# Order of the work on all engines in the attention stages of a fused two-block transformer kernel

## The edit

Each engine's step is now a list of small calls, and the order of these calls is new on all engines, for plain and for rotary stages. Plain and rotary stages have different orders of the bank fills, and the wait before a fill is found from that order. Of the copies out of PSUM, in plain stages VectorE now has keys 2 and queries 0 (before: keys 2 and 3), and the first half of the attention result, and ScalarE has queries 1, keys 3 and the second half; in rotary stages VectorE takes the second half of the attention result. Plain scores are issued in two parts, and the first transposes of the probabilities stand before the scores. On GpSimd in the rotary stages the second normalization of b-1 stands at the start of step b, and two sums of rotated queries and keys stand before the first normalization. The statistics of the context rows (VectorE) and their inverse roots (GpSimd), which were made in the gated MLP stage and at its end over 64 columns at once, are made in the second stage, one column a step. The last steps of a stage run through the same lists, with what has no sequence left out.

The diff, cut to its core, in this order: the fills, GpSimd, ScalarE, VectorE, TensorE. The old orders stand in the kernel above; the new small calls not shown (`turned`, `attended`, `norm`, `sums`, ...) each call the function of the kernel of that kind when the sequence exists, and do nothing otherwise.

```diff
 QK = 4
 SLOTS = 4
 FLEX = 4
-FILLS = ("T0", "T1", "Q0", "T2", "T3", "Q1", "V0", "Q2", "O0", "O1", "Q3", "V1", "TURN", "OUT")
-
-
-def flex(name, par):
-
-    return 4 + (len(FILLS) * par + FILLS.index(name)) % FLEX
+OUT_LAG = 1
+PLAIN_FILLS = ("T0", "T1", "Q0", "Q1", "T2", "T3", "V0", "Q2", "O0", "O1", "Q3", "V1", "OUT", "TURN")
+ROTARY_FILLS = ("T0", "T1", "Q0", "T2", "T3", "V0", "Q1", "Q2", "O0", "O1", "Q3", "V1", "TURN", "OUT")
+
+
+def fill_before(fills, name, back):
+
+    at = fills.index(name) - back
+    return fills[at % len(fills)], -(at // len(fills))
...
+                def context_spread(st, b, slot):
+                    if st["cross"] and not st["rot"] and off(st, b, 0):
+                        inv_std("ctx", b + 1, c_mean_var[:, bass.ds(b, 1), 1], at_b(c_rstd, b))
+
+                def spread(st, b, slot):
+                    late = off(st, b, -OUT_LAG - 1)
                     if late:
                         new_inv_std(*late)
+
...
+                def plain_step(b, slot):
+                    now = (st, b, slot)
+                    bias(*now)
+                    first_spread(*now)
+                    spread(*now)
+                    norm(*now, 0)
+                    norm(*now, 1)
+                    lower(*now)
+                    context_spread(*now)
+
                 def rotary_step(b, slot):
...
+                    now = (st, b, slot)
+                    before = earlier(*now, 1)
+                    if before:
+                        norm(*before, 1)
+                        bias(*before)
+                    spread(*now)
+                    sums(*now, 0)
+                    sums(*now, 1)
+                    norm(*now, 0)
+                    sums(*now, 2)
+                    sums(*now, 3)
+                    lower(*now)
 
                 over(pool, rotary_step if st["rot"] else plain_step)
...
@@ -461,8 +505,6 @@
                 over(pool, step)
                 new_inv_std(st, NB - 2)
                 new_inv_std(st, NB - 1)
-                if st["gated"]:
-                    inv_std("ctx", NB, c_mean_var[:, :, 1], c_rstd[:, :])
 
...
+                def plain_step(b, slot):
+                    now = (st, b, slot)
+                    turned(*now, 0)
+                    weights(*now)
+                    exp(*now, 0)
+                    qk(*now, 1)
+                    exp(*now, 1)
+                    values(*now, 0)
+                    exp(*now, 2)
+                    attended(*now, 1)
+                    exp(*now, 3)
+                    qk(*now, 3)
+                    values(*now, 1)
+                    feed(*now)
+
                 def rotary_step(b, slot):
...
+                    now = (st, b, slot)
+                    turned(*now, 0)
+                    turned(*now, 1)
+                    exp(*now, 0)
+                    turned(*now, 2)
+                    turned(*now, 3)
+                    values(*now, 0)
+                    exp(*now, 1)
+                    attended(*now, 0)
+                    exp(*now, 2)
+                    exp(*now, 3)
+                    feed(*now)
+                    values(*now, 1)
 
...
-                    dve.wait_ge(*((rstd_ready["ctx"], 1) if st["cnorm"] else (ld_c, DMA_INC)))
+                    dve.wait_ge(*((rstd_ready["ctx"], NB) if st["cnorm"] else (ld_c, DMA_INC)))
...
+                def context(st, b):
+                    if st["cross"] and not st["rot"] and off(st, b, 0):
+                        return [("ctx", seq(c, b), seq(c_mean_var, b), b + 1)]
+                    return []
+
+                def finish(st, b, slot):
+
+                    late = off(st, b, -OUT_LAG - 1)
                     if late:
...
+                        add_product(*late, flex(st, slot - 1, "OUT"))
+                        result_statistics(*late, *context(st, b))
...
+                def plain_step(b, slot):
+                    now = (st, b, slot)
+                    before = earlier(*now, 1)
+                    if before:
+                        inverse(*before, 1)
+                    first_statistics(*now)
+                    finish(*now)
+                    peaks(*now, 0)
+                    turned(*now, 1)
+                    keys(*now, 0)
+                    peaks(*now, 1)
+                    turned(*now, 2)
+                    peaks(*now, 2)
+                    turned(*now, 3)
+                    center(*now)
+                    keys(*now, 2)
+                    attended(*now, 0)
+                    inverse(*now, 0)
+                    peaks(*now, 3)
+                    weights(*now)
+
                 def rotary_step(b, slot):
...
+                    now = (st, b, slot)
+                    before = earlier(*now, 1)
+                    if before:
+                        inverse(*before, 1)
+                    finish(*now)
+                    peaks(*now, 0)
+                    peaks(*now, 1)
+                    products(*now, 0)
+                    peaks(*now, 2)
+                    peaks(*now, 3)
+                    center(*now)
+                    products(*now, 1)
+                    inverse(*now, 0)
+                    products(*now, 2)
+                    attended(*now, 1)
+                    products(*now, 3)
 
...
-                    context = [("ctx", seq(c, b), seq(c_mean_var, b), b + 1)] if st["gated"] else []
                     if off(st, b, -2):
                         add_product(*off(st, b, -2), 5 + par)
-                        result_statistics(*off(st, b, -2), *context)
-                    else:
-                        statistics(*context)
+                        result_statistics(*off(st, b, -2))
                     gated(b, par)
...
+                def free(st, b, slot, name):
+
+                    done, back = None, 0
+                    while not done:
+                        back += FLEX
+                        other, k = fill_before(st["fills"], name, back)
+                        if isinstance(b, int) and b - k < 0 and not st["prev"]:
+                            return
+                        done = emptied(st, b - k, other) if not isinstance(b, int) or b >= k else (
+                            emptied(st["prev"], NB + b - k, other))
+                    wait(pe, *done)
+
...
+                def plain_step(b, slot):
+                    now = (st, b, slot)
+                    turned(*now, 0)
+                    scored(*now, 0)
+                    scored(*now, 1)
+                    turned(*now, 1)
+                    qk(*now, 0)
+                    qk(*now, 1)
+                    turned(*now, 2)
+                    turned(*now, 3)
+                    values(*now, 0)
+                    qk(*now, 2)
+                    attended(*now, 0)
+                    attended(*now, 1)
+                    qk(*now, 3)
+                    values(*now, 1)
+                    finish(*now)
+                    feed(*now)
+
+                def rotary_step(b, slot):
+                    now = (st, b, slot)
+                    turned(*now, 0)
+                    scored(*now, 0)
+                    scored(*now, 1)
+                    turned(*now, 1)
+                    qk(*now, 0)
+                    turned(*now, 2)
+                    turned(*now, 3)
+                    values(*now, 0)
+                    qk(*now, 1)
+                    qk(*now, 2)
+                    attended(*now, 0)
+                    attended(*now, 1)
+                    qk(*now, 3)
+                    values(*now, 1)
+                    feed(*now)
+                    finish(*now)
+
+                over(pe, rotary_step if st["rot"] else plain_step)
+                run_out(st, rotary_step if st["rot"] else plain_step)
```

More of the change, by code:

```diff
@@ L280, in over, with run_out @@
                 step(b, b % SLOTS)
+        def run_out(st, step):
+            if not st["next"]:
+                for b in range(NB, NB + 3):
+                    step(b, b % SLOTS)
         block = ctx.enter_context(nc.Block())
@@ L415, in attention, with bias @@
                                 rotated(st, st, half, half, 0, i)
[L417 to L420, removed]
+                def bias(st, b, slot):
+                    if off(st, b, 0):
+                        add_bias(st, b)
+                def context_spread(st, b, slot):
+                    if st["cross"] and not st["rot"] and off(st, b, 0):
+                        inv_std("ctx", b + 1, c_mean_var[:, bass.ds(b, 1), 1], at_b(c_rstd, b))
@@ L427, in plain_step, with sums, lower @@
+                def sums(st, b, slot, i):
+                    pair = off(st, b, 2 - slot % 2)
+                    if pair:
+                        rotated(pair[0], st, b + 2, slot % 2, (slot + 2 - slot % 2) % SLOTS, i)
+                def lower(st, b, slot):
+                    fed = off(st, b, 4)
                     if fed:
                         input_lower(*fed, slot)
-                def rotary_step(b, slot):
[L431 to L446, removed]
```

(82 more changed lines are left out.)

241 lines of the change are left out of this document (76 added, 165 removed).

## The program it belongs to

```python
def block0(x, t, context):
    h = ada_ln(x, t, n1_w, n1_b);  x = attn(h, h, q1, k1, v1, o1_w, o1_b, 16) + x
    h = ada_ln(x, t, n2_w, n2_b);  x = attn(h, context, q2, k2, v2, o2_w, o2_b, 16) + x
    h = ada_ln(x, t, n3_w, n3_b);  a, gate = split(h @ ff_w1 + ff_b1)
    return a * gelu(gate) @ ff_w2 + ff_b2 + x

def attn(x, ctx, Wq, Wk, Wv, Wo, bo, heads):      # block1: q and k go through rope() first
    sim = einsum('bihd,bjhd->bhij', q, k) * 64 ** -0.5
    return einsum('bhij,bjhd->bihd', softmax(sim), v).reshape(b, n, 1024) @ Wo + bo

def block1(x, cond, context):
    h = adaln(x, cond, ln1);       x = attn_rope(h, h, sa_wq, sa_wkv, sa_wo, sa_bo) + x
    h = adaln(x, cond, ln1)
    ctx_n = ln(context, ca_lnc_w, ca_lnc_b)        # statistics of the context rows
    x = attn_rope(h, ctx_n, ca_wq, ca_wkv, ca_wo, ca_bo) + x
    h = adaln(x, cond, ln2);       return gelu(h @ ff_w1 + ff_b1) @ ff_w2 + ff_b2 + x
```

## The kernel as it stood

| | |
|---|---|
| time, median of 3 runs | 3696.7 us (3696.5 to 3697.67) |
| profiled execution | 3695.94 us, span 3694.1 us |
| TensorE busy | 3513.0 us (95%) |
| ScalarE busy | 2717.3 us (74%) |
| VectorE busy | 2541.2 us (69%) |
| GpSimd busy | 2117.2 us (57%) |
| DMA | 23.16 MB, 6 GB/s over the span |

### One profiled run, no edit

The page is one execution under the profiler, slowest core; times in us unless marked ns, Lnnn a source line. Parts: engine busy times, 40 slices in busy tenths (PEclk is TensorE's granted clock), DMA queues, the critical chain, the costliest instruction groups (busy, mean ns, idle before and its releaser), DMA issues.

```text
span 3694.1 us, 118896 instructions
## 1 busy us (share of the span) xinstructions
PE 3513.0 (95%) x39445; PEld 3225.7 (87%) x39445; DVE 2541.2 (69%) x6880; ACT 2717.3 (74%) x11281; POOL 2117.2 (57%) x2184
## 2 busy tenths in 40 slices
PE   7999999999999999999889999999999999999989
PEld 6999999989999999989878888888888888888889
DVE  5777777776666666669867776777667666766632
ACT  5777677777777777765467777777788888888877
POOL 3444444444444444433477777777777777777732
PEclk9999999999999999999999999999999999999999
DMA  6000000000000000000000000000000000000001
GB/s 139 0 0 0 0 0 0 0 17 2 0 0 0 0 0 0 0 23 0 17 2 0 0 0 0 0 0 0 1 2 0 0 0 0 0 0 0 1 13 34
DMA packets 33096, 23.16 MB, mean 6 GB/s; under 512 B 13087, under 2 KB 29535, under 8 KB 32991
## 3 DMA queue, kind: packets, MB, share of 16 engines
q1 hardware_dynamic: 32991, 21.81, 2.4%
HBM read 17.61 MB, written 4.19 MB: 6 GB/s over the span
## 4 chain that ended last, share of the span: by engine, by line
PE 62%; ACT 11%; POOL 10%; DVE 8%; issue 8%; DVEq 1%; ACTq 0%; POOLq 0%
PE bank L1026 10%; PE bank L1049 10%; PE bank L970 8%; PE bank L1016 7%; ACT probs L536 7%; PE bank L1003 7%; PE bank L972 6%; PE bank L971 6%; POOL kT L401 4%; PE bank L1039 4%; DVE rot_mul L807 3%; POOL probs L383 3%; POOL qT L401 2%; ACT v L526 2%; PE bank L1160 2%
## 5 line engine op out<-in xcount | busy, mean ns | idle before, releaser
L383 POOL TENSOR_TENSOR probs<-probs,inv_sum 128x1024 f32<-128x1024 f32 (+1 forms) x512 | 943.9, 1844 | 1033.9 <-DVE inv_sum L774 1033.9
L536 ACT ACTIVATE probs<-bank,neg_max 128x128 f32<-128x128 f32 (+1 forms) x4096 | 1490.6, 430 | 5.6 <-DVE neg_max L767 5.5
L536 ACT ACTIVATION_READ_ACCUMULATOR probs<-bank,neg_max 128x1 f32 x4096 | 1121.3, 274 | 0.0
L545 ACT ACTIVATE probsT<-bank 120x512 f32<-120x512 f32 (+1 forms) x640 | 357.9, 610 | 740.1 <-PE bank L1026 740.1
L807 DVE TENSOR_TENSOR rot_mul<-bank,turns 128x512 f32<-128x512 f32 (+1 forms) x1024 | 642.9, 669 | 338.3 <-POOL qT L401 261.8
L767 DVE TENSOR_REDUCE neg_max<-bank 128x4 f32<-128x512 f32 (+1 forms) x1024 | 649.5, 666 | 135.1 <-PE bank L1016 133.7
L1026 PE MATMUL bank<-ident,probs 128*128 128x128 f32 (+1 forms) x4096 | 544.0, 276 | 1.7 <-POOL probs L383 1.7
L1049 PE MATMUL bank<-w_o,oT 128*128 128x128 f32 x4096 | 508.5, 277 | 7.8 <-ACT oT L552 3.2
L1039 PE MATMUL bank<-probsT,v 128*64 128x128 f32 (+1 forms) x8192 | 503.7, 276 | 8.4 <-ACT probsT L545 4.3
L1049 PEld LDWEIGHTS bank<-w_o,oT 128*128 128x128 f32 x4096 | 477.1, 192 | 38.2 <-ACT oT L552 23.7
L1039 PEld LDWEIGHTS bank<-probsT,v 128*64 128x64 f32 (+1 forms) x8192 | 442.0, 137 | 43.4 <-ACT probsT L545 5.3
(11 more groups left out here) (109 smaller groups left out, 6984.7 us busy)
## 6 DMA issues: line engine op xcount, KB each, us to landing
out<-x_all SPq DMA_DIRECT2D x64, 64.0 KB, 1.6
ctx_all<-in_ctx SPq DMA_DIRECT2D x1, 2880.0 KB, 33.8
rot_mul<-in_L_xcond_q SPq DMA_DIRECT2D x2, 512.0 KB, 6.1
w_o<-in_L_xcond_o_w SPq DMA_DIRECT2D x2, 512.0 KB, 12.7
rot_mul<-in_L_xcond_sa_wkv SPq DMA_DIRECT2D x2, 512.0 KB, 4.6
w<-in_L_xcond_ff_w SPq DMA_DIRECT2D x3, 256.0 KB, 4.4
rot_mul<-in_L_xcond_ca_wkv SPq DMA_DIRECT2D x2, 384.0 KB, 4.2
x_all<-in_x SPq DMA_DIRECT2D x1, 512.0 KB, 4.2
```

The costliest lines, as they stand in the source:

```text
L383: pool.tensor_tensor(pg, pg, r, ALU.mult).then_inc(p_ready, 1)
L536: last = act.activation(probs[:, c_, k, 0:nk], bank[c_][:, k * nk:(k + 1) * nk], ACT.Exp, bias=neg_max[:, par, h:h + 1], accum_out=row_sum ...
```

## Timing with the edit

Run time went down by 3.3%.

The kernel after takes 3573.4 us (median of 4 runs, 3572.82 to 3574.56) against 3696.97 us before; the ratio is 0.9666, 95% interval 0.9649 to 0.9683.

The account below looks back on a forecast made before the run. The prediction took TensorE to bound both kinds of attention stage, so only its waits could be won. Rotary 70, plain 12 and the power 12 summed to 94 us less, 3603 us, range 3575 to 3645.

Parts of the forecast that it names:

- Plain stages: In the plain attention stages, copies spread anew were to win 12 of about 25 us of TensorE's waits.
- Rotary stages: In the rotary stages, reordering GpSimd was to take 1.28 us off the chain's 1.35 us excess: 70 of 80 us.
- an even exchange: In rotary stages, transposes before the scores bring ScalarE's early work forward by about the 0.67 us a values copy adds.
- The power between the stages: Between first MLP and rotary stage, GpSimd's 10.56 us power, done by column in the second stage, costs nothing: 12 us less.
- The further saving, on matmuls at a low clock: After the power's 11.22 us wait, TensorE's slower matmuls were to be saved too, within the 12 us.
- The way to the other side: ScalarE hands over later, so TensorE waits 0.6 us in each of 256 steps: 154 us against 94, 3757 us; slower 0.04.

## Review

### Why the prediction was wrong: right direction, but the plain stages held four times the gain that was counted

The kernel went from 3697 to 3573 us. The main cause is that TensorE, the busiest engine of all attention stages, lost stalls of a few tenths of a microsecond in each of 256 steps: 52 us in the plain stages and 58 us in the rotary stages. Another 9 us came from a power on GpSimd (the inverse roots of 64 columns of context statistics) that stood between two stages. The forecast named these three and had 12 us for the plain stages, 70 us for the rotary stages and 12 us for the power.

**Plain stages, 12 forecast and 52 measured: the step that failed.** The forecast took the listed idle time of TensorE, 6.2 us in 400, as all there was to win, 25 us, and counted half of it. Two stalls were there, and the profile understated both. The last key projection of a step waited for the bank of the first values, copied by ScalarE behind its third group of exponentials. Its row in the profile says 0.19 us idle, but from start to start the step lost 0.25 us. With only this copy moved ahead of those exponentials the kernel took 3669 us, against 3703 us beside it, and the plain stages 29 us less. The first values projection waited for the bank of queries 0, the first query projection, whose copy stood in the same queue of ScalarE. No row shows idle time there, only a first matmul of 0.49 us where the second values projection has 0.39 us. With the queries 0 given to VectorE as well (and keys 3 in exchange to ScalarE, and two copies of turned probabilities on VectorE one place earlier, and the power told below made column by column) the plain self-attention step went from 12.24 to 12.12 us, the first values projection from 0.79 to 0.70 us from start to start, and the plain stages were 45 us shorter than before; the kernel after has 12.09 us. TensorE's own order was not touched in these runs. The causes of the two stalls were ScalarE's exponentials ahead of copies on which TensorE waits, not TensorE's work.

The Trainium skill, in "Perfetto Trace Analysis", section "Identifying the Most-Contended Engine", says that matmul busy time is no good measure of how near TensorE is to its limit, because matmuls are pipelined, and that the busy share of weight loads is a better one, beside the share of the peak arithmetic. The traces agree: a stretch of a plain stage with 98.45 us busy in 100 had room for 3.4% more matmuls. The weight loads stood there at 90.6 us and went to 93.0 us, while the matmul row could rise by 1.55 us only.

**Rotary stages, 70 forecast and 58 measured, by another way than forecast: that the two lie so near is luck.** The step said that a query sum moved ahead of GpSimd's normalization takes its whole 1.28 us out of the chain to the last key sum, so that the wait of 1.35 us before every second scores nearly vanishes. That wait fell only from 88.6 to 53.6 us. The sum can't start before VectorE's second products, so the normalization is held by it. This is the chain in the kernel before, first TensorE's scores, of which the second had to wait for the last key sum (it ended at 2416.80 us):

```profile
2402.95 2.07 PE L1016 MATMUL bank<-kT,qT 32*128 32x128 f32 x64
2416.93 2.07 PE L1016 MATMUL bank<-kT,qT 32*128 32x128 f32 x64 [1.33 <-POOL kT L401]
```

And this is GpSimd's timeline in the kernel after (scores started at 2204.18 us, the reciprocals were done at 2211.95 us):

```profile
2211.71 1.28 POOL L422 TENSOR_TENSOR qT<-rot_mul 128x512 f32<-128x512 f32 x1 [1.36 <-DVE rot_mul L863]
2212.94 1.90 POOL L404 TENSOR_TENSOR probs<-probs,inv_sum 128x1024 f32<-128x1024 f32 x1
2214.80 2.50 POOL L422 TENSOR_TENSOR kT<-rot_mul 128x512 f32<-128x512 f32 x2
```

The normalization waits 1 us behind the query sum. The last key sum ends 13.1 us after the start of the scores, where in the kernel before it ended 13.9 us after it (means of the steps from 2000 to 2500 us): 0.8 us less, not 1.28. With that sum alone moved in the kernel before, it ended 13.3 us after the scores, the self-attention step fell by 0.30 us, the rotary stages by 13 us, and the kernel took 3684 us against 3703 us beside it.

The other part came from what the forecast had called an even exchange or left out. The first transposes ahead of the scores bring the queries, VectorE's products and the whole chain forward against the scores. With these transposes alone put back behind the scores in the kernel after, it took 3606 us, 33 us more, and the last key sum ended 13.5 us after the scores in place of 13.1. The forecast had let them only make up for a copy on ScalarE. And the second half of the attention result, copied by VectorE, ends a stall of some 0.2 us before the output projection that no list of waits shows as such. Given to VectorE alone in the kernel before, it took 14 us out of the rotary stages. It did so in the step without a wait (12.59 to 12.28 us); the step behind which the key sum was awaited fell by 0.07 us only. In the whole change a pair of self-attention steps fell from 14.05 + 12.59 to 13.23 + 12.33 us, so a quarter of its gain lies in steps that had shown no wait at all. These three single changes, 13, 14 and 31 us, come near the 58 us, but they were made on two different kernels, so that sum is not a proof that nothing else counts. The second normalization in the next step, and the values copied earlier on ScalarE, were not tried alone.

**The power between the stages, 12 forecast and 9.3 measured.** Made column by column in an earlier stage, it no longer holds TensorE, as the step said. TensorE's wait behind it went from 11.2 to 1.9 us, in the kernel after:

```profile
1780.11 0.55 PE L1052 MATMUL bank<-h_hi,w_q_hi 128*128 128x256 f32 x1 [1.90 <-ACT h_hi L543]
1780.46 0.41 PE L1053 MATMUL bank<-h_lo,w_q_hi 128*128 128x256 f32 x1
```

The further saving, on matmuls at a low clock, hardly came. The gap is still 21.9 us long, and 17 of its projections take 0.41 us apiece, where 22 did before, against 0.28 us behind them. The granted clock over the 7 us from the first of them was 0.69, and 0.62 before. The columns in the second stage cost nothing, as forecast.

**The way to the other side** did not come: it was a new wait of TensorE, 0.6 us in each step, for a ScalarE that hands over later. ScalarE is busy 80% of a plain stretch and 78% of a rotary one. What TensorE still waits for it in the attention stages is little, the largest group 4.2 us in 3 times, as against 4.3 us before.

Some 7 us of the plain stages, between the edits told above and the whole change, were not traced further.

### What to carry to other kernels

When an engine looks busy nearly all the time (98.45% here), compare the spacing of its repeated work from start to start, phase by phase, before taking the idle time as the most that can be won. A short stall can hide in a first matmul that is 0.1 us longer, but compare it with one behind the same kind of work: behind transposes it was as long without a stall. With a ring of banks, look for each fill up which copy empties its bank and what stands ahead of that copy in its engine's queue: one copy moved ahead of a group of exponentials was worth 29 us here. And a task moved ahead of another on an engine shortens the chain behind only if its own input is there by then.

### What the runs showed of the hardware that was not expected

An instruction of VectorE was held up by one of GpSimd. A normalization of 120 x 96 elements on VectorE took 0.32 us in the kernels before and after. With the second query sum moved alone it took 1.28 us in all 64 steps, where it started just behind the start of a 1.30 us addition on GpSimd; it ended 0.07 us behind it. The normalization of x just ahead of it, which had started 0.16 us before that addition, took its usual 0.33 us. In that kernel TensorE's wait for the key sum all but went in the cross-attention, and the new wait for VectorE, 30.7 us, took its place; that the held-up normalization is its cause was read from the timelines, not tried alone. The Trainium skill, "SBUF — State Buffer", section "Who interferes with whom", says that GpSimd and a VectorE instruction in a mode with two ports, which a tensor_scalar can enter, exclude each other: whoever issues first holds the ports for its whole instruction and the other blocks. The trace agrees where GpSimd came first, with 1.28 us for 0.32. Where VectorE came first, with the normalization of x, no hold-up shows: the addition behind it took 1.30 us, as the one at 3014.80 us did. That this instruction ran in such a mode is not shown by a run.

Another VectorE instruction was drawn out too: an addition of two 128 x 2 operands takes 0.16 us as a rule in the kernel before, and in one step took 1.92 us, from 2057.84 to 2059.76 us, when a normalization ran on GpSimd from 2057.85 to 2059.74 us.

The power on GpSimd took 0.55 us for one column and 10.56 us for 64 columns in one instruction. As single columns it is 64 x 0.55 = 35 us of GpSimd's time in all, more than three times as much, and the kernel is still 9 us faster, as in the trace no instruction waits for them.
